# Attention scores: a projection without replicated weights, hi/lo rows stacked by DMA, score operands of 32 rows

## The chip, the cores and the metric

The kernel runs on one core of a Trainium2 chip. The metric is the device time of one execution in microseconds; the kernel before was timed in three runs. Every number below comes from these times or from one profiled execution.

## The reference, cut to what matters

One transformer block on x of shape (8, 256, 128), in float32: eight batches of 256 tokens, 16 heads of 8 features. `mod` gives shift, scale and gate vectors per batch.

```python
h = _layernorm(x, axis=-1) * (1 + ca) + sa
# _L0_attn_ref:
q = x @ w_q.T;  k = x @ w_k.T;  v = x @ w_v.T          # (B, S, 16, 8) after reshape
scores = jnp.einsum('bqhd,bkhd->bhqk', q, k) * 8 ** -0.5
weights = jax.nn.softmax(scores, axis=-1)
out = jnp.einsum('bhqk,bkhd->bqhd', weights, v)
x = x + ga * (concat @ w_o.T)
h = _layernorm(x, axis=-1) * (1 + cb) + sb
x = x + gb * _L0_ffn_ref(h, ...)                        # 8 routed experts, top 2, and a shared one
```

## The kernel before, in words

All products that need accuracy are made of float32r parts: a value is split into a high part and the rest (hi and lo), and `product` (L1060) sums hi*hi, lo*hi and hi*lo in three matmuls, L1062 to L1064.

The attention is a software pipeline over batches. `bodies` (L297) calls `body(b, par)` of every engine for b = -2 to 7; bodies 2 to 5 are two turns of a device loop of two bodies each, the others are unrolled. A body has 16 slots, one per head. In body b, PE makes the key scores of batch b (`scores_k`, head i in slot i, transposed scores that ACT exponentiates in `exps`), the query scores of batch b+1 (`scores_q`, from which DVE takes row maxima in `maximum`), and the projection of batch b+2 (`qk_step`). The maxima have to be subtracted before the exponential, and that is done inside the matmul of the key scores: the operands have extra rows that hold the negated maximum (hi and lo) on the query side and a one on the key side. Two PSUM banks each serve the query scores (S_BANK) and the key scores (ST_BANK), so PE may be two slots ahead of DVE and of ACT. The order in a slot and the slots of the other work are written out by hand: the tables `..._AT` (L50 to L77) give the slot at which each engine does a step, and each engine runs its list strictly in order, with semaphores between engines.

For the projection of a batch, the weights of q and k are laid out four times in `wrep` (`replicated`, L828), so that one product gives 128 rows for a group of four heads: for each head 8 rows for each of the combinations hi*hi, lo*hi and hi*lo, and 8 spare rows in which the maxima (rows 24 and 25 of 32) and ones sit. Per batch there are four steps of two products each, at slots 5, 8, 11 and 14; ACT copies a masked high part (`hi_part`, L515) and DVE subtracts it (`stacked`, L746), which leaves hi in some rows and lo in others, in `stage`. POOL then copies the query rows into `Qst` and writes the key rows four times into `Kx`, each time with the rows of one head kept and the others multiplied by zero (`copy_group`, L418). Because of these zeros a score matmul can use all 128 rows: the query scores of a slot are one matmul of 512 columns (two heads), the key scores two matmuls of 256 columns.

The maxima go through a transposition on PE (`maximaT`), a hi copy by ACT and a lo subtraction by DVE (`maxima_hi`, `maxima_lo`), and four DMAs of 4 KB per half batch into the rows of `Qst` (`maxima_rows`, L359, on the SP queue). Attended values (`attend`, L1135, 32 output columns per matmul, 16 matmuls per group of four heads) come at slots 5, 9, 13 and at slot 0 of the next body. The SP queue does nothing else in the bodies; the loads of all inputs are issued on it before them. After body 7 the feed-forward part follows (`chunk`), and its preparation for the first twelve tiles stands in the slots of body 7. POOL also splits the feed-forward weights (`split_w13`) between the copies.

## Time and profile before

| what | value |
|---|---|
| median of 3 runs | 362.74 us (362.5 to 363.11) |
| the profiled execution: its span, first to last instruction | 365.1 us |
| PE busy, of the span | 324.1 us, 89% |
| DVE, ACT, POOL busy | 79%, 62%, 52% |
| body -1 | 18.3 us |
| bodies 0 to 5 | 115.3 us |
| body 6 | 17.0 us |

The profiled execution has only its span as its own time, and that is 2.4 us above the median of the timed runs. Busy time says how long an engine had work in it; as matmuls overlap, a busy PE need not be at its peak, and the distance between the starts of two matmuls is the better price. PEclk is the granted TensorE clock as a share of 2.4 GHz.

### The profile page before, as it was taken

The page shows a single profiled execution, that of the slowest core. Times are in us where ns is not written, and L with a number is a line of the kernel's source. Part 1 is how long each engine was busy: PE and PEld are TensorE (multiplying, and loading weights), DVE is VectorE, ACT ScalarE, POOL GpSimd, SP SyncE. Part 2 cuts the span into 40 slices and gives each one's busy share as a digit, 9 for nine tenths or more (in the row PEclk, how much of TensorE's full clock was granted, in tenths as well). Part 3 has the DMA queues.
Part 4 walks back from the last instruction along what each step waited for, and adds up shares of the span by engine and source line. Part 5 has one row for each costly group of instructions (what it writes and reads, how often), then busy time and mean ns, then how long its engine had stood idle before and what let it go on. Part 6 is the DMA issues. An engine that isn't in the chain of part 4 may idle for free.

```text
span 365.1 us, 6669 instructions
## 1 busy us (share of the span) xinstructions
PE 324.1 (89%) x1948; PEld 238.8 (65%) x1948; DVE 289.1 (79%) x577; ACT 224.5 (62%) x413; POOL 191.0 (52%) x256
## 2 busy tenths in 40 slices
PE   2368898999999999999599998869999999999974
PEld 2355666777777786867387675646777777776741
DVE  2779767788888888887642689997899999998982
ACT  1444678787878778777794457562645545464441
POOL 2079927474645555578000044744557577666770
PEclk9978999999999999999885899996999999999995
DMA  6800000000000000000000051102112311121210
GB/s 194 322 7 0 4 3 4 4 2 5 4 2 4 2 2 2 1 4 3 4 0 0 7 115 53 55 17 79 35 57 86 85 52 64 59 85 57 77 38 30
DMA packets 8071, 14.81 MB, mean 41 GB/s; under 512 B 2008, under 2 KB 2400, under 8 KB 7920
## 3 DMA queue, kind: packets, MB, share of 16 engines
q1 hardware_dynamic: 8032, 14.51, 12.5%
q8 instruction: 11, 0.18, 0.2%
q14 instruction: 12, 0.10, 0.1%
q10 hardware_dynamic: 16, 0.02, 0.0%
HBM read 13.15 MB, written 1.11 MB: 39 GB/s over the span
## 4 chain that ended last, share of the span: by engine, by line
PE 72%; DVE 11%; ACT 6%; issue 5%; DMA 3%; POOL 1%; POOLq 1%; DVEq 0%; SPq 0%; ACTq 0%
PE bank L1062 12%; PE bank L1064 11%; PE bank L1063 11%; PE bank L1145 9%; PE bank L1117 7%; PE bank L1317 7%; PE bank L1131 7%; DVE M L762 3%; PE bank L1175 2%; DMA F<-in_wmod 1%; PE bank L1160 1%; DMA cwB<-cw_scratch 1%; DVE F L1034 1%; DVE st L799 1%; PE bank L1187 1%
## 5 line engine op out<-in xcount | busy, mean ns | idle before, releaser
L762 DVE TENSOR_REDUCE M<-bank 128x2 f32<-128x512 f32 x128 | 85.5, 683 | 16.0 <-PE bank L1117 15.4
L462 POOL TENSOR_TENSOR F<-F 128x512 f32<-128x512 f32 x35 | 45.6, 1303 | 91.4 <-DVE F L1034 91.4
L537 ACT ACTIVATE F<-bank 128x512 f32<-128x512 f32 x128 | 73.6, 600 | 12.3 <-PE bank L1131 10.8
L1062 PE MATMUL bank<-Kx,w13h 128*128 (+1 forms) x144 | 70.4, 489 | 0.5 <-DVE F L988 0.5
L1117 PE MATMUL bank<-Kx,Qst 128*128 128x512 f32 x128 | 58.8, 464 | 8.5 <-DVE M L762 5.9
L425 POOL TENSOR_SCALAR Kx<-stage,cols 128x256 fp32r<-128x256 f32 x128 | 60.2, 490 | 0.0
L644 ACT ACTIVATE F<-bank,b 128x512 f32<-128x512 f32 x36 | 24.8, 688 | 54.9 <-PE bank L1064 54.9
L1131 PE MATMUL bank<-Qst,Kx 128*128 128x256 f32 x256 | 53.6, 295 | 4.8 <-ACT F L537 4.8
L1064 PE MATMUL bank<-Kx,w13h 128*128 (+1 forms) x144 | 57.5, 400 | 0.0
L1063 PE MATMUL bank<-Kx,w13l 128*128 (+1 forms) x144 | 57.5, 399 | 0.0
L422 POOL TENSOR_TENSOR Qst<-stage,zcol 128x256 fp32r<-128x256 f32 x32 | 19.8, 620 | 70.7 <-DVE stage L752 58.6
L1131 PEld LDWEIGHTS bank<-Qst,Kx 128*128 128x128 f32 x256 | 48.3, 198 | 10.8 <-ACT F L537 5.5
L453 POOL TENSOR_TENSOR F<-F,cwB 128x512 f32<-128x512 f32 x32 | 46.6, 1456 | 1.2 <-DMA cwB<-cw_scratch 1.2
L1317 PE MATMUL bank<-F,w 128*128 128x512 f32 x72 | 39.9, 637 | 4.4 <-POOL F L462 3.5
L1062 PEld LDWEIGHTS bank<-Kx,w13h 128*128 128x128 f32 x144 | 27.8, 193 | 14.7 <-issue 8.3
L1145 PE MATMUL bank<-F,Vb 128*32 128x256 f32 x512 | 36.0, 401 | 1.0 <-ACT F L537 0.7
L1117 PEld LDWEIGHTS bank<-Kx,Qst 128*128 128x128 f32 x128 | 24.6, 193 | 18.1 <-DVE M L762 9.9
L1063 PEld LDWEIGHTS bank<-Kx,w13l 128*128 128x128 f32 x144 | 27.7, 193 | 12.2 <-issue 7.2
L520 ACT ACTIVATE hiS<-bank,cols 128x512 fp32r<-128x512 f32 x32 | 23.4, 733 | 16.6 <-PE bank L1064 14.8
L991 DVE TENSOR_SCALAR F<-F 128x512 f32<-128x512 f32 x36 | 32.4, 900 | 1.2
L979 DVE SCALAR_TENSOR_TENSOR F<-bank,b,F 128x512 f32<-128x512 f32 x36 | 26.7, 743 | 7.0 <-ACT F L644 6.9
L1064 PEld LDWEIGHTS bank<-Kx,w13h 128*128 128x128 f32 x144 | 27.6, 192 | 6.4
(139 smaller groups left out, 568.8 us busy)
## 6 DMA issues: line engine op xcount, KB each, us to landing
cwB<-cw_scratch SPq DMA_DIRECT2D x32, 256.0 KB, 3.2
F<-in_w SPq DMA_DIRECT2D x1, 2304.0 KB, 11.2
xs<-in_x SPq DMA_DIRECT2D x4, 256.0 KB, 4.8
Qst<-mhl SPq DMA_DIRECT2D x64, 4.0 KB
out_y<-ga_b SPq DMA_DIRECT2D x4, 256.0 KB
w<-in_w SPq DMA_DIRECT2D x1, 576.0 KB, 12.1
F<-in_wmod SPq DMA_DIRECT2D x1, 384.0 KB, 4.7
w<-in_w SPq DMA_DIRECT2D x1, 256.0 KB, 4.9
```

The lines of the kernel that those rows point to most:

```text
L425: last = pool.tensor_scalar(Kx[:, par, J * g + j, :], stage[:, 1, g, :].bitcast(fp32), cols[:, 3 + j:4 + j], 0.0, ALU.mult, ALU.add)
L453: pool.tensor_tensor(X[r], pg[r], cwB[:, r, :], ALU.mult).then_inc(x_ready, 1)
L462: pool.tensor_tensor(av[r], X[r], sg[r], ALU.mult).then_inc(a_ready, 1)
L537: act.activation(pt[i % PE_RING], bank[ST_BANK + i % 2][:], ACT.Exp, scale=SCALE)\
L762: dve.tensor_reduce(out=M[:, par, i % 2, 2 * (i // 2):2 * (i // 2) + 2], in_=bank[S_BANK + i % 2][:].rearrange("p (a k) -> p a k", a=2), a ...
L1062: pe.matmul(out, hi, rhi, start=True, stop=False)
L1063: pe.matmul(out, lo, rhi, start=False, stop=False)
L1064: return pe.matmul(out, hi, rlo, start=False, stop=True)
L1117: pe.matmul(bank[S_BANK + i % 2][:], Qst[par][:, g, qt * P:(qt + 1) * P], Kx[:, par, 2 * pair:2 * pair + 2, :].rearrange("p a b -> p (a b) ...
L1131: last = pe.matmul(bank[ST_BANK + h % 2][:, k * S:(k + 1) * S], Kx[:, par, h, k * P:(k + 1) * P], Qst[par][:, h // J, :], start=True, stop ...
L1145: last = pe.matmul(bank[PV_BANK][32 * j:32 * j + 32, (g % 2) * S:(g % 2 + 1) * S], V[par][:, k, h, :], pt[h % PE_RING][:, k * S:(k + 1) * ...
L1317: last = pe.matmul(bank[Y_BANK][:], w2[:, n, :], av[n % R], start=False, stop=n == NX - 1)
```

## The change

The projection uses the plain weights `w4h` and `w4l`: one step per batch of two products (q and k, 128 features each), at slot 6. ACT copies the high part of both, DVE subtracts the low part, into `qkhl`. SP then writes the four arrays (q hi, k hi, q lo, k lo) to a DRAM scratch and reads them back with five DMAs into `Qst` and `Kst`, which puts feature d of head j at partitions 32j + 4d + 0, 1, 2 as hi/hi, lo/hi and hi/lo; the fourth row is for maxima and ones. There are three such buffers (`RING`); before a buffer is used again, its fourth query rows are zeroed by a DMA from `zrows`. `Kx`, `stage`, `wrep` and the POOL copies are gone. A score matmul reads the 32 partitions of one head: a slot has two query score matmuls and two key score matmuls of 256 columns each, in alternating order, and the key scores' head is two further in its group of four than the query scores' head. POOL takes over the normalisation from ACT, h_lo, the residual add of batches 0 to 5 from DVE, and splits the maxima before their transposition; ACT copies them out. Bodies -2 prepares batches 0 and 1 (slots 6 and 14), body b prepares b + 2. All bodies are unrolled. Buffers of the feed-forward part no longer share memory with `Kx`, `stage` and `hiS`, and the slots of its preparation in body 7 are one later.

The diff, cut: of removed functions only the first line stands, as the kernel above has them.

```diff
-    QK_AT, QKB_AT = (5, 8, 11, 14), (5, 8, 11, 14)
-    HI_AT, STACK_AT = (5, 8, 11, 14), (6, 9, 12, 15)
+    QK_AT, HI_AT, LO_AT, SECOND = 6, 6, 7, 8
+    RING = 3
...
-    XNT_AT, H_AT, HL_AT = 2, 3, 3
+    XNT_AT, H_AT = 2, 3
     V_AT, V_OUT_AT = 10, 11
     ATTEND_AT, ATTEND_OUT_AT = (5, 9, 13), (5, 10, 14)
     FOURTH_AT, FOURTH_OUT_AT = 0, 1
-    MAXT1_AT, PARTS1_AT = 0, 1
-    MAXT0_AT, PARTS0_AT = 9, 11
+    MAXT1_AT, MAXT0_AT = 1, 10
     OT_AT, DIV_AT = (5, 7), (4, 8)
     CT_AT, CHI_AT, CLO_AT = 13, 13, 13
-    QK1_AT, STACK1_AT = (2, 4, 6, 8), (2, 4, 6, 8)
-    XNT1_AT, H1_AT, HL1_AT = 0, 0, 0
     STD_AT, RSTD_AT = 2, 4
     GUARD_AT, GAB_AT, GA_AT, GA_OUT_AT = 2, 9, 12, 14
-    MHI0_AT, MHI1_AT = 9, 0
-    X2T_AT, GATE_AT = (4, 6, 7), (8, 9, 11)
-    ROOT_AT, H2_AT, GEXP_AT = 1, (4, 6, 8), 12
-    VAR_AT, XN2_AT, H2L_AT = 1, (2, 3, 4), (6, 7, 8)
+    MOUT0_AT, MOUT1_AT = 10, 1
...
+    qkd = nc.dram_tensor("qk_scratch", (NB, 4, P, S), fp32, kind="Internal").ap()
...
-        wrep = [sb(f"wrep{n}", [P, 2, H, 4, HD], f32r) for n in range(2)]
...
-        hiS = [sb(f"hiS{n}", [P, 2, S], f32r) for n in range(2)]
-        stage = sb("stage", [P, 2, G, S], f32r)
-        Qst = [sb(f"Qst{n}", [P, G, S], f32r) for n in range(2)]
-        Kx = sb("Kx", [P, 2, H, S], f32r)
+        qkhl = sb("qkhl", [P, 2, 2, S], f32r)
+        QK = [sb(f"QK{n}", [P, 2, G, S], f32r) for n in range(RING)]
+        Qst, Kst = [[QK[n][:, k, :, :] for n in range(RING)] for k in range(2)]
+        zrows = sb("zrows", [P // 4, G, S])
...
         def bodies(e, body):
 
-            for b in range(-2, 2):
+            for b in range(-2, NB):
                 body(b, b % 2)
-            with e.Fori(0, (NB - 4) // 2) as i:
-                body(2 * i + 2, 0)
-                body(2 * i + 3, 1)
-            for b in range(NB - 2, NB):
...
+        def prepared(b):
+            return (0, 1) if b == -2 else (b + 2,) if 0 <= b < NB - 2 else ()
+        def prepared_at(b, i, at):
+            for n, p in enumerate(prepared(b)):
+                if i == at + SECOND * n:
+                    return p
+            return None
+        def rows_count(b):
+            return DMA * (5 + 6 * (b // RING))
+        def head_of(i):
+            return J * (i // J) + (i + 2) % J
+        def slot_of(h):
+            return J * (h // J) + (h + 2) % J
...
-            def maxima_rows(b, par, half):
...
+            def maxima_rows(b, half):
+                sp.wait_ge(m_out, 2 * b + half + 1)
                 for part in range(2):
                     for g2 in range(2):
-                        sp.dma_start(Qst[par][24 + part:P:32, 2 * half + g2, :].bitcast(fp32),
-                                    mhl[J * g2:J * g2 + J, half, part, :].bitcast(fp32)).then_inc(mrow[half], DMA)
+                        sp.dma_start(Qst[b % RING][4 * part + 3:P:32, 2 * half + g2, :].bitcast(fp32),
+                                    mrows[8 * part + J * g2:8 * part + J * g2 + J, half, :].bitcast(fp32))\
+                         .then_inc(mrow[half], DMA)
+            def score_rows(b):
+                n = b % RING
+                if b == 0:
+                    sp.wait_ge(rows_init, 2 * RING + 1)
+                if b >= RING:
+                    sp.wait_ge(st_mm, SLOTS * (b - RING + 1))
+                    sp.dma_start(Qst[n][3:P:4, :, :].bitcast(fp32), zrows[:]).then_inc(rows_in[n], DMA)
+                sp.wait_ge(lo_ready, b + 1)
+                sp.dma_start(qkd[b].rearrange("x p s -> p x s"),
+                            qkhl[:].bitcast(fp32).rearrange("p l a s -> p (l a) s")).then_inc(qk_out, DMA)
+                sp.wait_ge(qk_out, DMA * (b + 1))
+                sp.dma_start(QK[n][0:P:4, :, :, :].bitcast(fp32).rearrange("p a g s -> p (a g) s"),
+                            qkd[b, 0:2].rearrange("x (g i) s -> i (x g) s", g=G)).then_inc(rows_in[n], DMA)
+                for c, dst, x in ((1, Qst[n], 2), (1, Kst[n], 1), (2, Qst[n], 0), (2, Kst[n], 3)):
+                    sp.dma_start(dst[c:P:4, :, :].bitcast(fp32), qkd[b, x].rearrange("(g i) s -> i g s", g=G))\
+                     .then_inc(rows_in[n], DMA)
 
             def body(b, par):
                 if has(b, 0):
-                    maxima_rows(b, par, 1)
+                    maxima_rows(b, 1)
+                for p in prepared(b):
+                    score_rows(p)
                 if has(b, 1):
-                    maxima_rows(b + 1, 1 - par, 0)
+                    maxima_rows(b + 1, 0)
...
-            def copy_group(b, par, g, reuse):
...
+            def normalise(b):
+                if b == 0:
+                    pool.wait_ge(rstd_done, 1)
+                elif b == FIRST // TB:
+                    pool.wait_ge(rstd_done, 2)
+                if b > 0:
+                    pool.wait_ge(xnT_done, b)
+                for k in range(TB):
+                    t = TB * b + k
+                    last = pool.tensor_scalar(xn[:, k, :], xs[:, t, :], mv1[:, t, 0:1], rstd1[:, t:t + 1],
+                                              ALU.subtract, ALU.mult)
+                last.then_inc(xn_ready, 1)
+            def h_lo(b, par):
+                pool.wait_ge(h_ready, 2 * b + 2)
+                pool.tensor_tensor(hl[par][:], hf[:], hh[par][:].bitcast(fp32), ALU.subtract).then_inc(hl_ready, 1)
+            def maxima_split(b, par, half):
+                pool.wait_ge(max_done, SLOTS * b + 8 * half + 8)
+                if b > 0:
+                    pool.wait_ge(mT_done, 2 * (b - 1) + half + 1)
+                m = M[:, par, :, 8 * half:8 * half + 8]
+                pool.tensor_scalar(Mhl[:, half, :, 0, :], m, 1.0, 0.0, ALU.mult, ALU.add).then_inc(m_split, 1)
+                pool.wait_ge(m_split, 4 * b + 2 * half + 1)
+                pool.tensor_tensor(Mhl[:, half, :, 1, :], m, Mhl[:, half, :, 0, :].bitcast(fp32), ALU.subtract)\
+                 .then_inc(m_split, 1)
+            def residual_sum(b):
+                pool.wait_ge(rt_ready, b + 1)
+                xt = xs[:, TB * b:TB * b + TB, :]
+                pool.tensor_tensor(xt, rt[:], xt, ALU.add).then_inc(x2_ready, 1)
+            for n in range(RING):
+                pool.memset(Qst[n].bitcast(fp32), 0.0).then_inc(rows_init, 1)
+            pool.wait_ge(ones_done, 1)
+            pool.wait_ge(rows_init, RING + 1)
+            for n in range(RING):
+                pool.tensor_scalar(Kst[n], Qst[n].bitcast(fp32), ones_rows[:], 0.0,
+                                   ALU.add, ALU.add).then_inc(rows_init, 1)
 
             def body(b, par):
-                if has(b, 2):
-                    for g in range(G):
-                        copy_group(b + 2, par, g, has(b, 0))
-                if isinstance(b, int) and b == NB - 2:
-                    pool.wait_ge(copied, G * NB)
-                    pool.memset(cwT, 0.0).then_inc(cwT_zero, 1)
-                if isinstance(b, int):
-                    for n in {-2: (0, 1), -1: (2,), 0: (3,), 1: (4,), NB - 2: (5, 6), NB - 1: (7, 8)}[b]:
-                        split_w13(n)
+                if has(b, -2):
+                    residual_sum(b - 2)
+                if has(b, 0):
+                    maxima_split(b, par, 1)
+                for p in prepared(b):
+                    normalise(p)
+                    h_lo(p, p % 2)
+                if has(b, 1):
+                    maxima_split(b + 1, 1 - par, 0)
+                if b == -1:
+                    pool.memset(cwT[:], 0.0).then_inc(cwT_zero, 1)
+                for n in {-1: (0,), 0: (1,), 1: (2, 3), 2: (4,), 3: (5,), 4: (6,), 5: (7,), 6: (8,)}.get(b, ()):
...
-            def maxima_hi(b, half):
+            def maxima_out(b, half):
                 act.wait_ge(mT_done, 2 * b + half + 1)
-                if later(4 * DMA * b):
+                if b > 0:
                     act.wait_ge(mrow[half], 4 * DMA * b)
-                act.activation(mhl[:, half, 0, :], bank[T_BANK][0:8, 0:S], ACT.Identity).then_inc(m_split, 1)
+                act.activation(mrows[:, half, :], bank[T_BANK][0:16, 0:S], ACT.Identity).then_inc(m_out, 1)
...
-            def hi_part(b, n):
...
+            def hi_part(b):
+                act.wait_ge(qk_mm, b + 1)
+                if b > 0:
+                    act.wait_ge(qk_out, DMA * b)
+                act.activation(qkhl[:, 0, :, :], bank[A_BANK][:].rearrange("p (a b) -> p a b", a=2), ACT.Identity)\
                  .then_inc(hi_ready, 1)
...
+            dve.tensor_reduce(out=ones_rows[:], in_=ident[:].rearrange("p (j r) -> p j r", j=J)[:, :, 3:8:4], axis=AX.XY,
+                              op=ALU.add).then_inc(ones_done, 1)
...
-            def h_lo(b, par):
...
-            def stacked(b, n):
...
+            def lo_part(b):
+                dve.wait_ge(hi_ready, b + 1)
+                dve.tensor_tensor(qkhl[:, 1, :, :], bank[A_BANK][:].rearrange("p (a b) -> p a b", a=2),
+                                  qkhl[:, 0, :, :].bitcast(fp32), ALU.subtract).then_inc(lo_ready, 1)
...
-            def maxima_lo(b, half):
...
             def residual(b):
                 dve.wait_ge(o_mm, b + 1)
+                if b > 0:
+                    dve.wait_ge(x2_ready, b)
                 dve.tensor_tensor(rt[:], out_psum(b).rearrange("p (t d) -> p t d", t=TB),
                                 ga_b[:, bass.ds(b, 1), :].to_broadcast([P, TB, D]), ALU.mult)\
                  .then_inc(rt_ready, 1)
-                dve.wait_ge(rt_ready, b + 1)
-                xt = xs[:, bass.ds(TB * b, TB), :]
-                dve.tensor_tensor(xt, rt[:], xt, ALU.add).then_inc(x2_ready, 1)
+                if b >= NB - 2:
+                    dve.wait_ge(rt_ready, b + 1)
+                    xt = xs[:, TB * b:TB * b + TB, :]
+                    dve.tensor_tensor(xt, rt[:], xt, ALU.add).then_inc(x2_ready, 1)
...
-            def qk_step(b, par, n, k):
+            def qk_step(b, par):
 
                 pe.wait_ge(hl_ready, b + 1)
-                if k == 0 and not (isinstance(b, int) and b < 2):
-                    pe.wait_ge(stage_ready, 4 * b + n)
-                qk, half = n % 2, n // 2
-                g = 2 * half + k
-                wh = wrep[0][:, qk, J * g:J * g + J].rearrange("p h c d -> p (h c d)")
-                wl = wrep[1][:, qk, J * g:J * g + J].rearrange("p h c d -> p (h c d)")
-                last = product(a_bank(b, n)[:, k * S:(k + 1) * S], wh, wl, hh[par][:], hl[par][:])
-                if k == 1:
-                    last.then_inc(qk_mm, 1)
+                if b == 0:
+                    pe.wait_ge(wsplit, 2)
+                else:
+                    pe.wait_ge(lo_ready, b)
+                for qk in range(2):
+                    last = product(bank[A_BANK][:, qk * S:(qk + 1) * S], w4h[:, qk, :], w4l[:, qk, :],
+                                   hh[par][:], hl[par][:])
+                last.then_inc(qk_mm, 1)
...
-            def scores_q(b, par, i):
...
-            def scores_k(b, par, h):
...
+            def query_scores(b, i, qt):
+                g, r = i // J, slice(32 * (i % J), 32 * (i % J) + 32)
+                return pe.matmul(bank[S_BANK + i % 2][:, qt * S:(qt + 1) * S],
+                                 Qst[b % RING][r, g, qt * P:(qt + 1) * P], Kst[b % RING][r, g, :],
+                                 start=True, stop=True)
+            def key_scores(b, i, kt):
+                h = head_of(i)
+                g, r = h // J, slice(32 * (h % J), 32 * (h % J) + 32)
+                return pe.matmul(bank[ST_BANK + i % 2][:, kt * S:(kt + 1) * S],
+                                 Kst[b % RING][r, g, kt * P:(kt + 1) * P], Qst[b % RING][r, g, :],
+                                 start=True, stop=True)
+            def scores(b, i):
+                ahead, now = has(b, 1), has(b, 0)
+                if ahead:
+                    u = SLOTS * (b + 1) + i
+                    if i == 0:
+                        pe.wait_ge(rows_in[(b + 1) % RING], rows_count(b + 1))
+                    if u > 1:
+                        pe.wait_ge(max_done, u - 1)
+                    query_scores(b + 1, i, 0)
+                if now:
+                    u = SLOTS * b + i
+                    if i % (H // 2) == 0:
+                        pe.wait_ge(mrow[i // (H // 2)], 4 * DMA * (b + 1))
+                    if u == 0:
+                        pe.wait_ge(ga_ready, 2)
+                    if u > 1:
+                        pe.wait_ge(exp_done, u - 1)
+                    key_scores(b, i, 0)
+                if ahead:
+                    query_scores(b + 1, i, 1).then_inc(s_mm, 1)
+                if now:
+                    key_scores(b, i, 1).then_inc(st_mm, 1)
...
-            def maximaT(b, par, half):
...
+            def maximaT(b, half):
+                pe.wait_ge(m_split, 4 * b + 2 * half + 2)
                 if half == 1:
-                    pe.wait_ge(m_split, 4 * b + 2)
-                    if later(b - 1):
+                    pe.wait_ge(m_out, 2 * b + 1)
+                    if b > 1:
                         pe.wait_ge(ccl_ready, b - 1)
-                elif not (isinstance(b, int) and b == 0):
-                    pe.wait_ge(m_split, 4 * b)
+                elif b > 0:
+                    pe.wait_ge(m_out, 2 * b)
                 for k in range(TB):
-                    last = pe.transpose(bank[T_BANK][0:8, k * P:(k + 1) * P],
-                                       M[:, par, k, 8 * half:8 * half + 8], ident[:])
+                    last = pe.transpose(bank[T_BANK][0:16, k * P:(k + 1) * P],
+                                       Mhl[:, half, k, :, :].bitcast(fp32).rearrange("p a h -> p (a h)"), ident[:])
                 last.then_inc(mT_done, 1)
```

## Rows read from the trace of the kernel before

**Rows 1.** The page, part 1: busy time, share and instructions of each engine.

```profile
PE 324.1 (89%) x1948; PEld 238.8 (65%) x1948; DVE 289.1 (79%) x577; ACT 224.5 (62%) x413; POOL 191.0 (52%) x256
```

**Rows 2.** Stretches: window, us, busy of PE PEld DVE ACT POOL, clock, DMA, GB/s.

```profile
23.00:41.30 18.30, 15.19 (x67) 10.86 (x67) 15.23 (x36) 7.49 (x15) 18.13 (x34) 0.81 0.00 1
41.30:156.60 115.30, 110.19 (x952) 85.40 (x952) 93.94 (x180) 93.51 (x188) 62.73 (x122) 1.00 0.01 3
156.60:173.60 17.00, 16.19 (x140) 11.73 (x140) 13.73 (x29) 11.89 (x26) 14.35 (x19) 1.00 0.01 3
```

**Rows 3.** Timeline of PE, body 3, slots 0 to 6: start, us, instruction, [idle, releaser].

```profile
98.27 0.45 PE L1117 MATMUL bank<-Kx,Qst 128*128 128x512 f32 x1
...
102.69 0.50 PE L1117 MATMUL bank<-Kx,Qst 128*128 128x512 f32 x1 [0.56 <-DVE M L762]
...
104.49 0.38 PE L1062 MATMUL bank<-hh,wrep 128*128 128x256 f32 x1
...
104.95 0.28 PE L1062 MATMUL bank<-hh,wrep 128*128 128x256 f32 x1
105.06 0.28 PE L1063 MATMUL bank<-hh,wrep 128*128 128x256 f32 x1
...
105.39 1.07 PE L1145 MATMUL bank<-F,Vb 128*32 128x256 f32 x16
106.39 0.50 PE L1117 MATMUL bank<-Kx,Qst 128*128 128x512 f32 x1
106.73 0.40 PE L1131 MATMUL bank<-Qst,Kx 128*128 128x256 f32 x2
106.96 0.40 PE L1117 MATMUL bank<-Kx,Qst 128*128 128x512 f32 x1
```

**Rows 4.** Timeline of PE, two slots back to back, and slot 7 of body 6.

```profile
113.16 0.40 PE L1117 MATMUL bank<-Kx,Qst 128*128 128x512 f32 x1
...
113.63 0.40 PE L1117 MATMUL bank<-Kx,Qst 128*128 128x512 f32 x1
...
164.33 0.39 PE L1117 MATMUL bank<-Kx,Qst 128*128 128x512 f32 x1
```

**Rows 5.** Timeline of DVE (two maxima), then groups by line: count, busy, mean ns.

```profile
121.50 1.26 DVE L762 TENSOR_REDUCE M<-bank 128x2 f32<-128x512 f32 x2
...
L520 ACT ACTIVATE hiS<-bank,cols 128x512 fp32r<-128x512 f32 x32 | 23.4, 733 | 16.6 <-PE bank L1064 14.8
...
L752 DVE TENSOR_TENSOR stage<-bank,hiS 128x512 fp32r<-128x512 f32 x32 | 21.8, 683 | 2.6 <-ACT hiS L520 2.5
...
L768 DVE TENSOR_TENSOR mhl<-bank,mhl 8x256 fp32r<-8x256 f32 x16 | 6.5, 404 | 1.3 <-ACT mhl L502 1.3
```

**Rows 6.** DMAs: a store on the chain, loads to landing, issue on SP (min/median/max ns).

```profile
208.57 2.35 DMA cw_scratch<-stage
...
F<-in_w SPq DMA_DIRECT2D x1, 2304.0 KB, 11.2
...
DMA to landing us min/median/max: 3.0/3.2/5.8
...
L363 SPq DMA_DIRECT2D Qst<-mhl x64: 497/497/632, 38.0 to 177.9; - x64
```

The third of these rows is that of the 32 loads `cwB<-cw_scratch`, 256 KB each.

**Rows 7.** The start: timeline, and two groups of POOL.

```profile
8.15 0.42 DVE L724 CAST w4h<-w 128x512 fp32r<-128x512 f32 x1
...
12.58 0.88 ACT L494 ACTIVATE xn<-xs,shift,rstd 128x128 f32<-128x128 f32 x2 [1.20 <-DVE mod L740]
...
23.02 0.58 PE L1117 MATMUL bank<-Kx,Qst 128*128 128x512 f32 x1 [2.26 <-POOL Kx L425]
...
L425 POOL TENSOR_SCALAR Kx<-stage,cols 128x256 fp32r<-128x256 f32 x128 | 60.2, 490 | 0.0
...
L413 POOL TENSOR_SCALAR w13h<-F 128x512 fp32r<-128x512 f32 x9 | 5.9, 660 | 0.0
```

**Rows 8.** A stretch of body 7, columns as in rows 2.

```profile
192.00:195.00 3.00, 3.00 (x16) 3.00 (x15) 0.14 (x1) 1.36 (x3) 0.00 (x0) 0.50 0.00 0
```

196 lines of the change are left out of this document (49 added, 147 removed).

## The prediction, made before the changed kernel ran

> **What bounds the kernel now.** I read the page's busy line first [rows 1]: PE is busy 89% of the span, DVE 79%, ACT 62%, POOL 52%. These are averages over stages, so the second view is the table by stretches [rows 2], cut where a batch's query scores begin. A "body" is one turn of the loop over batches: it computes the key scores of batch b, the query scores of b+1 and the projections of b+2. The stretch 23.0 to 41.3 is body -1, the next one bodies 0 to 5 together (115.3 us, 19.2 each), then body 6 (17.0 us, no projection in it). After 173.6 come body 7 and the feed-forward part, whose instructions the diff does not touch except for a later slot here and there. The reader should see two things in [rows 2]: in body -1 POOL is busy 18.13 of 18.30 us, so the copies into Qst and Kx bound it; in bodies 0 to 5 PE is busy 110.2 of 115.3 us, so PE in program order sets the pace, with DVE at 81% as the engine it now and then waits for (0.56 us before 102.69 in [rows 3]). The third view is PE in time order [rows 3, 4]; from the distance between starts, not from the modelled durations, come the true prices: a score slot back to back costs 0.47 us for 1024 columns (113.16 to 113.63 [rows 4]), so a pass of 256 columns 0.117 us (104.95 to 105.06 shows one), sixteen attend matmuls 1.00 us.
>
> **The change, term by term, for one body (0 to 5).**
>
> PE. The projection falls from 24 passes of 256 columns (4 steps of 6) to 6. 18 x 0.117 = 2.1 us less. A score slot was 512 + 256 + 256 columns in three matmuls; it is now four of 256, the same 1024 columns. If the array does them one behind the other, the slot stays at 0.47 us. There is no row with operands of 32 partitions. The nearest are the attends: operands 32 columns wide, 16 in 1.00 us, 0.0625 us each [rows 3] against 0.117 for a full pass of the same 256 columns, so matmuls in different strips of the array do overlap there. Bounds for a slot: 4 x 0.0625 = 0.25 to 4 x 0.117 = 0.47 us. But DVE needs about 0.6 us per slot (two maxima in 1.26 us, the second at 0.58 after the first [rows 5]), so only slots with other PE work gain: about eight, up to 0.22 each, 1.8 us. Against it, a change between strips and the whole array costs: the slot behind an attend takes 0.57 us (106.39 to 106.96) where it takes 0.47 elsewhere, and the excess lies ahead of its second matmul (0.34, 106.39 to 106.73). That is 0.1 us per change, now at some 12 more places a body: +1.1 us, or nothing if the 32-row form does not behave so. I take both halves, net zero to -0.7.
>
> The Trainium skill ("TensorEngine Tiling (Array Packing)", Key Properties) says that changing the tiling mode drains TensorE. The trace agrees with its direction by the 0.1 us just read; by it the sum is the 1.1 us that I have put against the overlap.
>
> DVE loses two maxima_lo (0.81) and three of four 0.68 us subtractions (2.05) [rows 5], besides one h_lo and one residual add: over 3 of the 15.7 us a body of [rows 2]. ACT loses three of four hi copies, 2.2 us, and two normalisations, and gets back nothing. POOL loses the copies, nearly all of its 10.5 us a body [rows 2], and gets two normalisations, h_lo, a residual add and four small splits, at 0.49 a piece for 256 columns [rows 7] under 4 us. All of that lies beside PE. What the path gets of it is the 0.56 us wait.
>
> What the body would take if nothing else stood in the way is read from body 6, which has no projection: 17.0 us, plus one projection (0.90 with its change of form, 104.49 to 105.39) and one pair of transposes (about 0.15, estimated from the 0.117 of a longer pass), less a DVE wait like the 0.56 us: 17.5, with the overlap 16.6 or so.
>
> **The new wait.** The rows that the scores read no longer come from a POOL copy but over DMA through DRAM, and they are needed at slot 0 of the next body (the first query score waits on rows_in, the first key score on mrow). The projection now stands at slot 6. Time from slot 0 to lo_ready: slots 0 to 5 took 98.27 to 106.39 = 8.12 us in [rows 3]; less the step in it (0.90) and the DVE wait (0.56) is 6.66; plus the scores of slot 6 (0.57, 106.39 to 106.96), the projection 0.9, hi 0.8 and lo 0.8 (0.73 and 0.68 in [rows 5], each some 0.1 behind its releaser) is 9.7. With the changes of form 10.2, with overlap 8.5. I take 9.2.
> Then the chain on SP. (1) 512 KB go to DRAM. A store of 48 KB lands in 2.35 us [rows 6]. 464 KB more at the 200 GB/s (2304 KB in 11.2 us) to 80 GB/s (256 KB in 3.2 us, fixed part included) of the load rows is 2.3 to 5.8; the first row holds the same fixed part and is the nearer one in size and in having the queue to itself, and some of its time is latency too: I take 3.5 us in all (bounds 2.35 and 8). (2) Five loads, 768 KB. Issue at about 0.47 each (0.497 for the maxima), so the last starts 1.9 us in; a 256 KB load lands in 3.0 to 5.8 us. 4.8 us, bounds 3.9 and 7.7. (3) The same queue then carries the four maxima DMAs of half 0, which were issued freely before: behind five issues (2.35 us) four more at 0.497, the last starts at 3.5 + 2.35 + 1.6 = 7.4 us, and 4 KB land in no more than the 2.35 us of the 48 KB store; 1.9 is my estimate. That is 9.3 us after lo_ready, later than the rows (8.3). I take 9.3, bounds 7.3 and 12.
> Slots 7 to 15 give cover of 164.33 to 173.60 = 9.3 us less the 1.6 for hi and lo, 7.7 us [rows 4]. So PE stands still for 1 to 2 us at each slot 0, and the body is not the sum of an engine but 9.2 + 9.3 = 18.5 us. Of the 1.7 to 2.6 us that PE alone would give (19.2 less 17.5 or 16.6), 0.7 arrives: 6 x (19.2 - 18.5) = 4.3 us. What is queued behind the waiting matmul is everything PE does; DVE and ACT run dry behind it.
>
> **Body 6** has no chain to wait for at its end: -0.7 us (the DVE wait). **Start.** Before, the first score is at 23.02, 9.6 us behind the end of its normalisation (12.58 + 0.88) [rows 7], and POOL's copies of the first group, five instructions of 0.49 or more, are the last of it. After, POOL first fills three 128x1024 Kst buffers with a tensor_scalar that waits for the ones (behind the w4h cast at 8.57): 0.66 per 512 gives 4.0 us, 0.49 per 256 gives 5.9; it ends at 12.8 to 14.7. Then it normalises, at most 0.49 each: done at 14.5, 1 us later. From there 9.6 less the copies (2.5) and less one of the two steps of hi and lo that the first group needs today (1.4) is 5.7: lo is ready at 20.2, the rows 8.3 us later at 28.5, 5.5 us after today's first score. Body -1 loses its POOL bound: DVE had 15.2 us in it, of which some 5 go (six or so subtractions of 0.68, the small ones), and with PE at 0.81 of its clock it makes 12 to 13 us instead of 18.3. Body 0 then starts at 41 as today: 0 +- 3 us. The unrolled loop, the larger rings and the feed-forward part I set at 0: what is unrolled is 19 us long, and a loop's branch is a small part of that.
>
> Sum against the span: 365.1 - 4.3 - 0.7 = 360.1. The runs shown have a median of 362.7, 2.4 under the profiled span, so 357.7, said as 358.
>
> **Rivals.** (A) Slower: the DMA chain is longer than its cover by more than PE saves. Place: slot 0 of bodies 0 to 5. It decides from 19.2 - 9.2 = 10.0 us; each microsecond above costs 6. At 11.2 us (3.5, then the last load starting 1.9 later and landing in the 5.8 of the slowest load row): 6 x 20.4 = 122.4, +7.1, start +1.9, body 6 -0.7: 371. For it: 1 KB pieces, 1.3 MB a body, where all DMA of bodies 0 to 5 is 3 GB/s today [rows 2]. Against it: the queues carry nothing else then.
> (B) Chain at 7.3 us or less and the strips overlap: the body is PE's 16.6 us. 6 x 2.6 = 15.6, body 6 -1.5, start -1: 345. For it: the attends' 0.0625 us. Against it: four issues of 0.497 and five before them alone are 4.4 us of that chain.
> The Trainium skill ("TensorE: Matmul & The Clock Gate", Part 3, Measured speedup vs the span model) gives 3.07x for four row tiles. By it a slot comes near 0.25 us, and where the chain holds the body, only T = 8.5 remains of it, some 4 us in all; no row here has such a form.
> (C) The granted clock falls to 1.2 GHz in the bodies, as at 192 to 195 (0.50) after the gate's 8-column matmuls and a wait [rows 8]: PE busy 18.4 us a body nearly doubles where it is dense, at least +7 us a body, 400 and more. Against it: body -1, with its gaps, still shows 0.81.
>
> **Chances.** Forecast (chain 8.3 to 10.2, 352 to 364) 0.45; A 0.27; B 0.20; C 0.05; something flat 0.03. The measurement can tell 0.2%, 0.7 us, from no change. Faster: B and most of the forecast, 0.60. Same 0.06. Slower: A, C and an edge of the forecast, 0.34. Range 344 to 371: it cuts off C and the worse half of A.
>
> **What would show it.** PE idle before the first score of each body, released by a Qst DMA, 1 to 2 us: right; none: B; 3 or more: A. Body length 18.5. From the last lo subtraction of a body to the next first key score 9.3 us. The first query score 1 us or so ahead of the first key score, as mrow comes last. A slot inside dense PE work at 0.47 (no overlap) or toward 0.25. First score at 28.5. PEclk below 1.0 in bodies: C. The forecast is wrong above all if the store and load pair lands in under 6 us or over 10.

## The result and the profile after

The changed kernel takes 411.9 us (median of 4 runs, 408.1 to 414.3) against 362.9 us before: a ratio of 1.130, 95% interval 1.122 to 1.138. The forecast was 358 us with a range of 344 to 371. The profiled execution has a span of 409.0 us against 365.1, 43.9 us more. (Kernels whose granted clock falls scatter far more from run to run than the others, so below a time is the median of all runs, a ratio is of undisturbed runs alone, and where a profiled execution lies off its kernel's median the text says so.)

The page's busy lines of the changed kernel and the row of the granted clock (tenths of full speed, 40 slices of the span) come first. They answer to [rows 1]:

```profile
PE 337.3 (82%) x1932; PEld 221.7 (54%) x1932; DVE 261.1 (64%) x514; ACT 201.0 (49%) x373; POOL 155.8 (38%) x164
...
PEclk9999955577595975857597757999899999999996
```

The clock row of the kernel before:

```profile
PEclk9978999999999999999885899996999999999995
```

Every engine but PE has less to do, as foreseen: DVE 28 us less, ACT 23, POOL 35. PE has 16 matmuls fewer and 13 us more of busy time. The clock row tells why. Before, the loop over the batches ran at full clock. After, from the sixth slice (about 51 us, where body 0 begins) to the 25th it stands between 5 and 9, most often at 5 or 7. The 9s ahead of it are not a full clock: the trace has no record of the clock before its first rise, and the row counts such time as full. Matmuls of 128 columns in body -1 start 0.21 us apart (44.88 to 45.09) where they start 0.11 apart at full clock (115.05 to 115.16), and the first record, a rise, is at 49.4; in the kernel before it is at 19.9.

The stretches of the changed kernel, columns as in [rows 2]: body 0, bodies 2 to 6, then body 7 to the start of the feed-forward part.

```profile
52.00:72.70 20.70, 18.06 (x126) 10.36 (x130) 10.23 (x16) 11.33 (x23) 5.02 (x9) 0.52 0.20 66
...
97.10:122.10 25.00, 20.30 (x162) 12.10 (x162) 13.07 (x25) 12.71 (x27) 6.42 (x13) 0.71 0.19 60
122.10:145.80 23.70, 19.80 (x162) 11.69 (x162) 13.07 (x25) 12.71 (x27) 4.90 (x9) 0.73 0.20 63
145.80:170.80 25.00, 21.82 (x163) 13.04 (x163) 12.63 (x24) 12.75 (x27) 5.54 (x10) 0.66 0.19 61
170.80:193.90 23.10, 21.04 (x163) 12.47 (x162) 13.36 (x26) 12.79 (x28) 5.74 (x10) 0.68 0.21 64
193.90:215.20 21.30, 18.51 (x155) 10.68 (x154) 12.22 (x24) 11.26 (x24) 3.42 (x7) 0.71 0.01 3
```

Bodies 2 to 5, which took 18.7 to 19.5 us, now take 23.1 to 25.0, with a mean clock of 0.66 to 0.73 in place of 1.00. Body 6 waits for no score rows and issues no projection; it went from 17.0 us [rows 2] to 21.3, again at 0.71. The 43.9 us lie as follows. Body 0 starts at 52.0 in place of 41.3: 10.7. Bodies 0 to 5 take 141.9 in place of 115.3: 26.6. Body 6: 4.3. Everything behind it: 2.3.

PE in time order in body 2 of the changed kernel (start, us, instruction, [idle before, releaser]) answers to [rows 3]:

```profile
97.12 0.53 PE L1113 MATMUL bank<-QK 32*128 32x256 f32 x1 [1.00 <-DMA QK<-qk_scratch]
98.59 0.58 PE L1121 MATMUL bank<-QK 32*128 32x256 f32 x1 [0.94 <-DMA QK<-mrows]
...
99.31 1.93 PE L1159 MATMUL bank<-F,Vb 128*32 128x256 f32 x16
101.18 0.58 PE L1113 MATMUL bank<-QK 32*128 32x256 f32 x1
...
110.38 0.41 PE L1068 MATMUL bank<-hh,w4l 128*128 128x256 f32 x1
110.59 0.40 PE L1069 MATMUL bank<-hl,w4h 128*128 128x256 f32 x1
...
112.30 0.38 PE L1113 MATMUL bank<-QK 32*128 32x256 f32 x1
112.30 0.38 PE L1121 MATMUL bank<-QK 32*128 32x256 f32 x1
112.52 0.28 PE L1113 MATMUL bank<-QK 32*128 32x256 f32 x1
...
112.57 0.38 PE L1113 MATMUL bank<-QK 32*128 32x256 f32 x1
113.00 1.07 PE L1159 MATMUL bank<-F,Vb 128*32 128x256 f32 x16
114.00 0.38 PE L1113 MATMUL bank<-QK 32*128 32x256 f32 x1
```

Three readings. The two waits of slot 0 are there, 1.00 and 0.94 us, released by the DMAs that were named. The same sixteen attend matmuls take 1.87 us at 99.31 and 1.00 at 113.00, and a full pass of 256 columns 0.21 (110.38 to 110.59) where it took 0.117: that is the clock at 1.2 GHz and at 2.4 GHz within one body. And the query and the key matmul of a slot do start in the same moment (112.30, 112.30), so the strips overlap: two slots back to back lie 0.27 us apart (112.30 to 112.57), where they lay 0.47 apart [rows 4]. That is not yet the price of a slot, as two slots in a row use four different strips and overlap as well: the two, with the change to the attends behind them, take 0.70 us (112.30 to 113.00), and elsewhere two slots start 0.02 us apart (118.45 and 118.47).

SP's issues in the changed kernel between body 2's lo half and body 3 (start, us, instruction):

```profile
113.14 0.36 SPq L387 DMA_DIRECT2D qk_scratch<-qkhl  x1
116.72 0.62 SPq L390 DMA_DIRECT2D QK<-qk_scratch  x1
117.38 2.93 SPq L393 DMA_DIRECT2D QK<-qk_scratch  x4
120.37 2.23 SPq L375 DMA_DIRECT2D QK<-mrows  x4
```

The lo half ends at 113.11. The first query score of body 3 starts at 122.14, 9.0 us later, the first key score at 123.75, 10.6 us later.

The start of the changed kernel, on POOL and on PE:

```profile
8.83 11.08 POOL L487 TENSOR_SCALAR QK<-QK,ones_rows 128x1024 fp32r<-128x1024 f32 x3 [2.44 <-DVE ones_rows L770]
19.89 1.58 POOL L459 TENSOR_SCALAR xn<-xs,mv,rstd 128x128 f32<-128x128 f32 x2
...
35.58 0.80 PE L1113 MATMUL bank<-QK 32*128 32x256 f32 x4 [5.48 <-DMA QK<-qk_scratch]
```

The fill of the three Kst buffers takes 11.08 us, 3.7 each, and the first normalisation waits behind it. The first score is at 35.58; it was at 23.02 [rows 7].

So two theories stood for the clock, and both fit the profile. **F (form):** matmuls on 32 rows do not keep the granted clock up, whether PE waits or not. **S (stall):** the new pauses at slot 0 let it fall. Beside them stood the question what the change would give at full clock.

### The profile page after: what moved, and what is told of

Read it like the earlier page. It is cut to its first block, busy times and chain, and to the rows that moved or that the text cites. A ratio compares the mean times of both kernels' runs of the same rounds, so it can differ in the third digit from the quotient of the medians.

```text
span 409.0 us, 5990 instructions
## 1 busy us (share of the span) xinstructions
PE 337.3 (82%) x1932; PEld 221.7 (54%) x1932; DVE 261.1 (64%) x514; ACT 201.0 (49%) x373; POOL 155.8 (38%) x164
## 4 chain that ended last, share of the span: by engine, by line
PE 55%; DVE 13%; DMA 8%; issue 7%; SPq 6%; POOL 5%; ACT 4%; POOLq 1%; ACTq 0%; DVEq 0%
PE bank L1113 9%; PE bank L1159 8%; PE bank L1067 8%; PE bank L1069 7%; PE bank L1068 7%; PE bank L1323 6%; DMA qk_scratch<-qkhl 5%; SPq L393 3%; DVE M L790 3%; POOL QK L487 3%; PE bank L1121 2%; DMA QK<-mrows 2%; PE bank L1189 2%; SPq L375 2%; DVE F L1039 2%
## 5 line engine op out<-in xcount | busy, mean ns | idle before, releaser
L1113 PE MATMUL bank<-QK 32*128 32x256 f32 x256 | 69.8, 426 | 22.1 <-DVE M L790 12.8
L1121 PE MATMUL bank<-QK 32*128 32x256 f32 x256 | 66.4, 416 | 9.1 <-ACT F L585 4.9
L1113 PEld LDWEIGHTS bank<-QK 32*128 32x128 f32 x256 | 43.8, 253 | 54.7 <-DVE M L790 28.3
L1067 PE MATMUL bank<-H2h,w13h 128*128 (+1 forms) x144 | 70.3, 488 | 0.1
L1069 PE MATMUL bank<-H2l,w13h 128*128 (+1 forms) x144 | 57.3, 398 | 0.0
L1068 PE MATMUL bank<-H2h,w13l 128*128 (+1 forms) x144 | 56.9, 395 | 0.0
L688 ACT ACTIVATE F<-bank,b 128x512 f32<-128x512 f32 x36 | 24.8, 689 | 54.1 <-PE bank L1069 54.0
L1121 PEld LDWEIGHTS bank<-QK 32*128 32x128 f32 x256 | 42.4, 249 | 12.6 <-DMA QK<-mrows 5.6
L1067 PEld LDWEIGHTS bank<-H2h,w13h 128*128 128x128 f32 x144 | 27.8, 193 | 13.9 <-issue 8.3
L1068 PEld LDWEIGHTS bank<-H2h,w13l 128*128 128x128 f32 x144 | 27.7, 192 | 11.9 <-issue 7.2
L1069 PEld LDWEIGHTS bank<-H2l,w13h 128*128 128x128 f32 x144 | 27.5, 191 | 6.3
L984 DVE SCALAR_TENSOR_TENSOR F<-bank,b,F 128x512 f32<-128x512 f32 x36 | 26.7, 742 | 5.9 <-ACT F L688 5.9
L697 ACT ACTIVATE F<-bank,b 128x512 f32<-128x512 f32 x36 | 24.7, 687 | 7.2 <-PE bank L1069 6.7
L993 DVE SCALAR_TENSOR_TENSOR F<-bank,b,F 128x512 f32<-128x512 f32 x36 | 26.8, 744 | 0.0
```

Source lines behind the costliest of these rows:

```text
L1067: pe.matmul(out, hi, rhi, start=True, stop=False)
L1068: pe.matmul(out, lo, rhi, start=False, stop=False)
L1069: return pe.matmul(out, hi, rlo, start=False, stop=True)
L1113: return pe.matmul(bank[S_BANK + i % 2][:, qt * S:(qt + 1) * S], Qst[b % RING][r, g, qt * P:(qt + 1) * P], Kst[b % RING][r, g, :], start=T ...
L1121: return pe.matmul(bank[ST_BANK + i % 2][:, kt * S:(kt + 1) * S], Kst[b % RING][r, g, kt * P:(kt + 1) * P], Qst[b % RING][r, g, :], start= ...
```

## Experiments

**1. The form alone, in the kernel before.** Both kernels keep the projection, the copies and the queues of before. The slot becomes four matmuls of 256 columns, query and key alternating, the key scores' head two further as in the change, on 32 rows or on all 128. The rows that b_form128 adds hold zeros in `Kx`.

```
+ r  = slice(32*(h % J), 32*(h % J) + 32)      # b_form32;  slice(0, P) in b_form128
- pe.matmul(bank[S_BANK..], Qst[..][:, g, ..], Kx[:, .., 2*pair:2*pair+2, :])
+ pe.matmul(bank[S_BANK..], Qst[..][r, g, ..], Kx[r, .., i, :])      # and the key pair likewise
```

> The kernel before with one thing of the change: the score matmuls read the 32 partitions of one head (four of 256 columns a slot, query and key scores alternating, the key scores' head two further), on the operands that POOL copies as before; no rows over DMA, so no new wait at slot 0. Theory F (form: score matmuls on 32 rows do not keep the granted clock up): clock in bodies 0 to 5 at 0.8 or less, bodies over 20.5 us, time 372 or more. Theory S (stall: it is the wait for the DMAs at slot 0 that drops the clock): clock stays at 1.00, a slot in dense PE work takes about 0.27 us as in the changed kernel at full clock, time 355 to 364.

> As the kernel with 32-row score operands on the basis of before, with the same four matmuls of 256 columns in the same order, but each reading all 128 partitions (zeros in those of the other heads). Both theories: clock 1.00, bodies within 0.4 us of 19.2, time 361 to 367. Only the number of rows differs from its twin.

Measured: b_form32 396.4 us, ratio 1.090 [1.086, 1.094]; b_form128 365.8 us, ratio 1.002 [0.998, 1.007]. The order of the matmuls and their division into four cost nothing that the times can tell, at most 0.7% by the interval. The 32 rows alone cost 31 us, in a kernel with no new DMA and no new wait. The end of body -1 with bodies 0 and 1, then bodies 4, 5 and 6 of b_form32:

```profile
41.00:97.50 56.50, 50.64 (x358) 32.95 (x357) 32.95 (x57) 33.19 (x66) 21.60 (x41) 0.67 0.01 2
...
138.90:160.80 21.90, 21.16 (x183) 13.93 (x182) 16.51 (x34) 15.84 (x33) 9.87 (x20) 0.84 0.01 2
160.80:180.00 19.20, 18.12 (x183) 11.90 (x182) 16.18 (x33) 15.68 (x33) 10.09 (x20) 1.00 0.01 2
180.00:202.60 22.60, 20.46 (x155) 11.58 (x154) 13.75 (x28) 11.48 (x25) 14.32 (x19) 0.62 0.01 3
```

and one body of b_form128 (its profiled execution is 6.5 us over the median; the bodies are at full clock all the same):

```profile
104.50:124.30 19.80, 19.21 (x183) 15.50 (x182) 16.51 (x33) 15.87 (x33) 9.87 (x20) 1.00 0.01 2
```

The one body of b_form32 at a full clock also prices the overlap: 19.2 us, where the body before took 19.4 and the full-row twin 19.7. So even where the clock holds, the narrow rows give 0.2 us a body against the kernel before, 0.5 against the twin. F holds in its direction and its time; its clock of 0.8 or less came in body 0 alone (0.52), and bodies 1 to 4 stand at 0.82 to 0.92. The added rows do no work on values, since they are zeros, and they hold the clock all the same: what counts is the rows that a matmul takes, not what stands in them.

**2. The rows of the changed kernel widened.** The same one edit in the kernel after: `slice(32*..)` becomes `slice(0, P)` for both operands, so that a score adds in what the other rows hold; the exponent is scaled by 0.001.

> The changed kernel with all 128 partitions in each score matmul (a score is then the sum over four heads, and the exponential gets a scale of 0.001 of the real one, so this part is not the reference's); DMA chain and its wait stay. Theory F: clock 0.95 or more in bodies 0 to 5 and bodies of 18.5 to 19.5, time 368 to 380 (the late start of body 0, +10.7 us, stays). Theory S: the clock falls behind each wait as in the changed kernel, bodies of 22 us or more, time over 395.

Measured 387.3 us, ratio 1.066 [1.061, 1.070], so 24.6 us of the 49 lost come back with the full rows. The bodies are at 0.85 to 1.00 (bodies 3 and 5):

```profile
113.80:136.50 22.70, 20.22 (x162) 15.26 (x162) 13.05 (x25) 12.77 (x27) 5.33 (x10) 0.85 0.21 66
...
158.40:179.00 20.60, 18.01 (x162) 13.63 (x162) 13.10 (x25) 12.51 (x27) 5.79 (x11) 1.00 0.23 72
```

Neither theory's numbers came. F had asked for bodies under 19.5 us at 0.95 or more, S for 22 us or more throughout. With full rows and the pauses of slot 0 still there, bodies 1 to 4 stand at 0.85 to 0.92. In experiment 8 the pauses are shorter and five bodies of six are at 1.00. That points to the pauses: they cost some of the clock too, on top of the rows.

**3. The stall taken away, the narrow rows kept.** The store and the loads of batches 3 to 7 are left out, and the later scores use the rows of earlier batches.

> The changed kernel without the store to DRAM and the loads of rows for batches 3 to 7: their scores read the rows of batch 0, 1 or 2 that lie in the ring (this part is left out); only the 4 KB DMAs of the maxima stay. No wait for rows at slot 0. Theory F: clock in bodies 2 to 5 stays near 0.66, bodies of 21 us or more, time 395 or more. Theory S: clock 1.00, bodies near 16.6 us, time 355 to 370.

Measured 402.9 us, ratio 1.109 [1.103, 1.114]: 9 us better than the changed kernel, while the clock stays low.

```profile
96.10:116.50 20.40, 17.39 (x163) 10.76 (x162) 12.99 (x26) 12.58 (x28) 5.71 (x10) 0.83 0.01 3
157.00:182.00 25.00, 22.20 (x163) 13.21 (x163) 13.33 (x27) 12.64 (x28) 5.71 (x10) 0.60 0.01 2
```

The first row is body 2, and bodies 3 and 4 are like it (20.4 and 20.5 us at 0.83): 3.3 to 4.6 us under the changed kernel's, and better than F had said (21 us at 0.66). The second row is body 5, without any wait for a DMA, at 0.60. So the pauses have a share in the loss, and S alone does not carry it.

**4. Few rows, or two matmuls side by side?** b_form32 changes both at once: with two row strips at work together the array is also done sooner. This kernel gives the two matmuls of a slot the same rows.

```
  def head_of(i):
-     return J * (i // J) + (i + 2) % J
+     return i
```

> The kernel before with the score matmuls on 32 partitions, as in b_form32, but the query and the key matmuls of a slot take the same 32 rows (no two of them side by side). b_form32 measured 396.4 with a granted clock of 0.85, its twin on 128 partitions 365.8. Theory F1 (it is the few rows of each matmul that let the granted clock fall): clock below 0.9 again, time 380 to 405. Theory F2 (it is that two matmuls run side by side, so that the array is done sooner and idles more): clock near 1.00 in the bodies, time 362 to 370.

Measured 432.0 us, ratio 1.168 [1.151, 1.184], worse than b_form32, and outside both brackets on the slow side. Two bodies:

```profile
101.50:136.50 35.00, 34.91 (x181) 24.14 (x180) 17.10 (x33) 17.11 (x35) 11.74 (x23) 0.51 0.01 2
...
162.40:183.70 21.30, 20.68 (x182) 14.91 (x180) 16.39 (x33) 15.84 (x33) 9.82 (x20) 1.00 0.01 2
```

The first row is the strongest one of this study: PE is busy 34.91 of 35.00 us, and the granted clock is 0.51. No pause is there to be blamed: the view of PE's waits has none between 101.5 and 136.5, and from 101.9 the clock stays at 1.2 GHz for 47.8 us with PE busy for 47.63 of them. The Trainium skill ("TensorE: Matmul & The Clock Gate", HAM oscillation — how this bites in real kernels) explains a falling clock in a kernel by DMA waits between groups of matmuls; here the same fall comes with no wait at all. The second row prices the overlap against narrow rows without it: 21.3 us against 19.2, 2.1 us a body. What that overlap buys is what the narrow form costs first, since a slot of four full-row matmuls takes 0.47 (123.19 to 123.66 in b_form128) and one of four narrow ones without overlap 0.66 (172.10 to 172.76).

**5. Half the rows.** As b_form32, with strips of 64 rows (the masked keys leave one head of two).

> The kernel before with the score matmuls on 64 partitions (two heads, of which the masked keys leave one), four of 256 columns to a slot as in b_form32 (396.4, clock 0.85) and b_form128 (365.8, clock 1.00 in the bodies). Theory F (the fewer rows a matmul uses, the less it holds the granted clock): in between, 368 to 392, with some bodies at 1.00 and some below 0.9. Rival: anything under the full array is alike, 390 to 400; or 64 rows already hold the clock, 363 to 368.

Measured 381.8 us, ratio 1.045 [1.039, 1.051], in between: 1.090, 1.045, 1.002 for 32, 64 and 128 rows. The end of body -1 with bodies 0 and 1, then bodies 2 and 3 (its profiled execution is 7 us over the median):

```profile
41.00:89.40 48.40, 44.13 (x355) 30.14 (x355) 32.52 (x57) 32.98 (x66) 21.47 (x41) 0.84 0.01 3
89.40:109.10 19.70, 18.92 (x181) 12.70 (x180) 16.49 (x34) 15.74 (x33) 11.87 (x22) 1.00 0.02 4
109.10:130.10 21.00, 20.10 (x182) 13.34 (x182) 16.34 (x34) 15.76 (x33) 10.07 (x20) 0.92 0.01 2
```

This also bears on a rival that no run takes apart: that it is the many changes between strips and the whole array that let the clock fall. b_form64 has as many of them as b_form32 and loses half as much, so they can't be all of it.

**6. The pauses taken away in the complete kernel.** First the start alone is mended (memsets of 1.0 for the `tensor_scalar` fill), then the projection and its halves are moved one slot ahead as well.

```
- pool.tensor_scalar(Kst[n], Qst[n].bitcast(fp32), ones_rows[:], 0.0, ALU.add, ALU.add)
+ pool.memset(Kst[n].bitcast(fp32), 1.0)
- QK_AT, HI_AT, LO_AT, SECOND = 6, 6, 7, 8
+ QK_AT, HI_AT, LO_AT, SECOND = 5, 5, 6, 8          # a_fast_q5 only
```

> The kernel after with Kst filled by three memsets of 1.0 ahead of the loads in place of three tensor_scalar that add a column of ones (11.1 us on GpSimd, 8.83 to 19.91). Theory: these stand in front of the first normalise, so the first query score moves from 35.6 to 26 to 30, body 0 from 52.0 to 43 to 46, and the time from 411.9 to 402 to 407. Rival: the start waits for something else by then (statistics, the parameters of the normalisation, the first DMAs), and the time falls by under 3 us. The granted clock of the later bodies stays at 0.66 to 0.75 by either.

> a_fastinit (402.8) with the projection, its hi and its lo half one slot earlier (5, 5, 6 for 6, 6, 7). Theory F: the pauses at slot 0 (0.9 to 1.8 us, twice) go for the most part, but the bodies stay at a clock of 0.65 to 0.8: 396 to 403. Theory S: with the pauses gone the clock returns, bodies at 0.9 or more, 370 to 390.

a_fastinit: 402.8 us, ratio 1.104 [1.092, 1.115]. The three memsets take 2.72 us, the first score is at 28.20, and the first key score, with which body 0 starts, at 45.33 in place of 52.00: 6.7 us back. (The expectation of a_warm_b0 below has 43.2, which is a place inside body -1.) a_fast_q5: 404.5 us, ratio 1.112 [1.105, 1.119], no better than a_fastinit; its profiled execution took 398.0. Its waits of PE over bodies 3 to 5 (113 to 186 us: us in total, times, longest), ahead of them a body of the same kernel:

```profile
113.40:137.40 24.00, 20.13 (x163) 12.23 (x163) 12.84 (x26) 12.72 (x27) 5.70 (x10) 0.72 0.20 63
...
PE bank L1118 <- DMA QK<-mrows: 3.3, 3, 1.2
...
PE bank L1110 <- DMA QK<-qk_scratch: 0.5, 1, 0.5
```

The wait for the score rows is all but gone (0.5 us once in three bodies), that for the maxima rows is left (about 1.1 us a body), and the clock is 0.72 as before. A body still takes 24 us. Theory S gave 370 to 390 us and failed; F's clock came, its time (396 to 403) was just missed.

**7. Work added to hold the clock.** If it is the work of the whole array that holds the clock, then more of it must bring the clock back, although TensorE has more to do. Each added matmul takes all 128 rows and 256 columns, and nobody reads its result. In a_warm and a_warm2 they begin in body -1, in the other two in body 0; in the slot behind the projection (8, or 7) PE also waits for the lo half before them. a_warm keeps the slow fill of the start.

```
  scores(b, i)
+ if i in WARM:      # slots 0 to 4 and 8 to 15; 1 to 4, 7, 8, 10, 12, 14 in a_fast_q5_warm
+     for _ in range(n):                         # n = 1 in a_warm, 2 in the other three
+         pe.matmul(bank[A_BANK][:, 0:S], w4h[:, 0, :], w4h[:, 2:4, :]..., start=True, stop=True)
```

> The kernel after with one more matmul per slot (all 128 rows, 256 columns, into the projection's bank while that is free; its output is read by nobody) in slots 0 to 4 and 8 to 15 of the bodies. If the granted clock follows what the whole array does (theory F), the added work raises it: clock of bodies 1 to 6 at 0.85 to 1.00, time 380 to 400 in spite of 13 more matmuls per body. If the clock follows the pauses at slot 0 (theory S), it stays at 0.65 to 0.75, the added matmuls cost 13 x 0.21 us a body, and the time is 412 to 435.

> a_warm with two such matmuls per slot and the fast fill of a_fastinit. Theory F: the clock of bodies 1 to 6 is at 0.95 to 1.00, time 365 to 385. Theory S: clock 0.65 to 0.75, time 405 to 440.

> a_warm2 (412, bodies 2 to 5 at a granted clock of 1.00 and 21.4 us) without the added matmuls of body -1, where they stood on the path (28.1 to about 60 in place of 28.2 to 43.2). Theory F: the added matmuls hold the clock of the bodies again, each 21 to 22 us at 1.00; 382 to 394. Rival: the clock held only because it was never let fall ahead of body 0; then bodies at 0.7 and over 24 us, 410 or more.

> a_fast_q5 with two added matmuls in nine slots of a body (1 to 4, 7, 8, 10, 12, 14) in place of thirteen. Theory F: they cost 9 x 0.43 = 3.9 us of TensorE a body at full clock; if they still hold the clock, a body is 19 to 20.5 us and the time 365 to 380; if nine slots are too few, the clock is 0.7 to 0.9, bodies over 23 us, 395 to 415.

One matmul per slot failed: 434 us (421 to 468); in its profile, a run of 441, bodies 0 to 5 are at 0.53, 0.50, 0.75, 0.74, 0.92 and 0.54. F had said 380 to 400 us for it, S 412 to 435. Two per slot did what F foretold of the clock, once it was up, and not of the time. The first row is a body of a_warm2, the second one of a_fast_q5_warm, which has two in nine slots; the third is the start of that kernel, from 1.6 us before body 0 to 4 us before its end:

```profile
124.00:145.40 21.40, 20.93 (x189) 13.91 (x188) 13.48 (x25) 13.19 (x27) 5.72 (x10) 1.00 0.22 70
```

```profile
116.70:137.30 20.60, 18.80 (x183) 12.25 (x182) 13.36 (x26) 13.00 (x27) 5.74 (x10) 1.00 0.23 74
...
43.00:66.00 23.00, 20.59 (x126) 13.27 (x122) 10.85 (x17) 12.16 (x24) 5.02 (x9) 0.63 0.18 59
```

With 26 and 18 matmuls more to do, a body is 1.7 to 3.8 us shorter than without them (23.1 to 24.9 in a_fastinit; 22.7 to 24.4 for bodies 2 to 5 of a_fast_q5), and the four bodies from 96.10 to 178.47 in a_fast_q5_warm each take 20.59 or 20.60. The whole kernels gained less, and all three missed F's times. a_warm2 takes 412 us (404 to 424; profiled at 405). Its body -1 takes 26.1 us (28.09 to 54.17) where a_fastinit needs 17.1 (28.20 to 45.33), and its body 0 another 27: the clock does not rise before 75.3. The first two rows below are from ahead of the rise, and the third, for comparison, is the same pair of added matmuls behind it. The 1.00 of the first line is time without a record, as in the result; the pair's 0.79 us against 0.50 tells the clock.

```profile
45.00:60.00 15.00, 15.00 (x59) 11.34 (x58) 4.89 (x8) 4.53 (x7) 1.99 (x4) 1.00 0.00 1
...
54.89 0.79 PE L1256 MATMUL bank<-w4h 128*128 128x256 f32 x2
...
124.40 0.50 PE L1256 MATMUL bank<-w4h 128*128 128x256 f32 x2
```

So the added work held a clock that was up, but for 47 us (28.1 to 75.3) it did not bring it up, with PE busy for 15.00 of the 15.00 us shown. a_warm_b0, without the added matmuls of body -1, takes 414 (398 to 417; profiled at 412). Its bodies 0 and 1 are at 0.53 and 0.76, and behind them one body of 28.0 us at 0.76 stands between others of 21.4 at 1.00, so that the same stream of instructions holds the clock in one body and loses it in another. a_fast_q5_warm takes 393.6 (profiled at 390.3), ratio 1.080 [1.073, 1.086], the best form with narrow rows, still 8% slower than before; its bodies 0 and 1 take 25.7 and 25.8 us, at 0.59 and 0.75.

**8. What is left at full rows.** The two repairs of experiment 6 on a_rows128, then the reloading taken away too (as in 3).

> The kernel after with its score matmuls on all 128 rows (what a row holds of other heads is added in, and the exponent is scaled by 0.001, so it computes other scores), with the fast fill of Kst and with the projection one slot earlier. a_rows128 alone measured 387.3. Theory C (the rest of the loss is the start and the chain through DRAM that paces a body): first score at 28 (8 earlier), pauses at slot 0 under 0.5, bodies 18.5 to 20 at a clock of 0.95 to 1.00, 358 to 372. Theory K (the clock falls also in this kernel, for its six projection matmuls where the kernel before had 24): bodies over 20.5 at 0.9 or less, 376 to 384.

> a_rows128_fast_q5 without the store and the loads of batches 3 to 7 (their scores use old operands), so that no body waits for the chain. Theory C: bodies 15 to 17.5 at a clock of 0.95 to 1.00, 345 to 355. Theory K: bodies 18 to 22 at 0.6 to 0.9, 360 to 380.

a_rows128_fast_q5: 372.8 us, ratio 1.023 [1.016, 1.030]. a_rows128_noreload: 369.2 us, ratio 1.012 [1.006, 1.017]. A body of each, in this order:

```profile
82.20:101.90 19.70, 18.35 (x164) 13.71 (x164) 13.02 (x26) 12.72 (x28) 5.73 (x10) 1.00 0.25 76
```

```profile
121.70:141.40 19.70, 17.87 (x165) 13.53 (x164) 13.00 (x26) 12.78 (x28) 5.72 (x10) 1.00 0.01 4
```

Theory C was right that the start and the chain were most of the rest (14.5 us of the 23), and that the clock holds, in five bodies of six (the sixth is at 0.92); its time for the first kernel (358 to 372) was missed by 0.8 us, and the pauses for the maxima rows are up to 1.2 us and not under 0.5. Theory K's times for the second kernel came (369.2 and 19.7 us), but not its cause, a clock of 0.6 to 0.9. Theory C was wrong on what the chain hides: without any reload the body still takes 19.7 us at full clock, not 15 to 17.5. PE's waits in that body say why:

```profile
125.35 0.44 PE L1085 MATMUL bank<-ident,xn 128*128 128x128 f32 x2 [0.60 <-POOL xn L463]
126.93 0.39 PE L1114 MATMUL bank<-QK 128*128 128x256 f32 x1 [0.19 <-DVE M L791]
128.06 0.63 PE L1190 MATMUL bank<-ident,OT 128*128 128x128 f32 x4 [0.40 <-ACT hh L563]
133.17 0.39 PE L1114 MATMUL bank<-QK 128*128 128x256 f32 x1 [0.46 <-DVE M L791]
137.61 0.39 PE L1114 MATMUL bank<-QK 128*128 128x256 f32 x1 [0.18 <-DVE M L791]
```

They are 1.83 us, in every such body: the normalised tiles, which POOL now makes behind the residual add and the splits (0.60), ACT's high part of h, `hh` (0.40), and DVE's maxima (0.83). PE's own work fell by only 0.9 us, 17.87 against the 18.77 of body 3 in the kernel before, whose row follows. b_form128, with the old projection and the slot of four matmuls, is busy 19.21 us: the new slot at full rows takes back 0.4 of what the projection gives.

```profile
98.30:117.70 19.40, 18.77 (x166) 14.55 (x165) 16.35 (x34) 15.69 (x33) 9.88 (x20) 1.00 0.01 3
```

So the gain of the projection went into waits and into the new slot. That the waits had been covered by the projection's own matmuls before is the likely reading; no run shows it apart.

**The ladder.** Each step by its ratio to the kernel before, in runs of its own chip: after 1.130; full rows 1.066; the start and one slot of the chain mended 1.023; no reload 1.012. So of 49 us, taken away in this order, about half is the narrow rows, a third the start with the late chain (and the clock that their pauses cost), about 4 us the rest of the chain, and about 4 us remain. None of these kernels beats the kernel before.

## Why the prediction was wrong

**The step that failed first: the clock.** The prediction's body was a sum of durations read at full clock. The runs showed a mean of 0.67 over bodies 0 to 5 in its place, 23.7 us a body for the 18.5 said. Rival C, the granted clock falling to 1.2 GHz in the bodies, was on the list with 0.05, priced at "400 and more", and it is what came: 412. Its size is in part luck. C had at least 7 us a body; bodies 0 to 5 took 4.4 us each more than before, and 10.7 us of the loss lie ahead of body 0, which C did not count. What spoke against it, body -1 with gaps and still 0.81, was the wrong witness twice. The 0.81 is a mean, and the fall is in it, right behind PE's wait of 2.26 us [rows 7]:

```profile
23.30:30.10 6.80, 6.28 (x20) 4.42 (x18) 4.96 (x12) 2.39 (x5) 6.80 (x15) 0.50 0.00 1
```

And that stretch has only full-row score matmuls, while the change altered what the matmuls use of the array. The row that bore on it stood in [rows 8]: narrow matmuls, PE busy 3.00 of 3.00 us and the clock at 0.50. It was read as the effect of 8-column matmuls and a wait, something apart from the bodies. What it said was that a busy PE is no guard of its clock; 32-row matmuls are another form that uses little of the array, and experiment 4 shows that the wait isn't needed. In the kernel before itself, the fall that [rows 8] lies in comes at 190.6, behind some twenty 8-column matmuls and with PE busy for 3.10 of the 3.10 us ahead of it (187.5 to 190.6).

**The overlap.** The mechanism was right, and the net size lies inside what was said: "zero to -0.7" a body, measured -0.2 in the one body of b_form32 at full clock (19.2 against 19.4), and -0.5 against its full-row twin. A slot among full-row work takes 0.43 (123.97 to 124.40 in a_warm2) where it took 0.47. A change between a strip and the whole array costs the 0.1 us that was taken: in b_form32_same, where the four matmuls of a slot follow one another in one strip, their starts lie 0.22, 0.12 and 0.12 apart, and the full-row matmul behind them comes 0.20 later (172.10 to 172.76). The Trainium skill ("TensorEngine Tiling (Array Packing)", Key Properties) has the drain at a change of tiling mode, and these distances agree with it. The row that the prediction read the 0.1 from did not single it out, though: the first score matmul of a slot takes 0.33 or 0.34 us also behind full-row transposes (101.39 to 101.72 in the kernel before) and behind another slot (103.28 to 103.62). And the prediction's 0.25 us for a slot by the factor of 3.07 is a slip, as 0.47 divided by 3.07 is 0.15.

**The chain.** Predicted: 8.3 us from the lo half to the rows, 9.3 to the first key score. Measured: 9.0 and 10.6. The store was right (3.5 said; 113.14 to 116.72 is 3.58). The issues of the four 128 KB loads take 0.73 each and that of the 256 KB one 0.62, where 0.47 was taken: 3.6 us in place of 2.35 for the five. The maxima DMAs behind them are 0.56 each for 0.497. Inside the bounds (7.3 to 12), and a miss of 1.3 us.

**T, from slot 0 to the lo half.** 9.2 said, 16.0 measured in the changed kernel (97.12 to 113.11). Most of the difference is the clock: the two attends ahead of the projection alone take 1.7 us more at 1.2 GHz. In a_rows128's body at full clock it is 11.7 (158.37 to 170.07), of which 1.47 lie between the first query and the first key score of slot 0: the sum began at the query score, but PE's order holds everything else behind the later wait for the maxima rows. The rest, 10.2, is 0.5 over the 9.7 that the prediction had without overlap and without changes of form, which is the sum that fits full rows. Where the 0.5 lies is not shown. From the lo half to the next first key score it is 10.3 (170.07 to 180.41), which makes 20.6 us from key score to key score.

**PE's body alone.** 17.5 us said, 19.7 measured at full clock with full rows and no reload, as much as in b_form128 with the old projection. The waits were set at zero on the ground that one DVE wait goes; instead those for POOL's tiles and for hh came and DVE's stayed, 1.83 us in all, and PE's work fell 0.9 us where 2.1 were counted. Moving the normalisation to POOL was booked as "beside PE". It is not: the two tiles take 1.58 us there (at most 0.98 said) behind an add of 0.73, and slot 2 waits for them. So with full rows at full clock the change gives nothing even without the chain. Narrow rows would take off some 0.5 us a body by the twins of experiment 1; that leaves 19.2, by estimate, where rival B had 16.6. No run had narrow rows, a full clock and no added work at once.

**The start.** 28.5 said for the first score, 35.58 measured. The fill is the mis-sized term: 4.0 to 5.9 us scaled from 512 columns (0.66) and from 256 (0.49), measured 11.08, 3.7 for each 1024 columns. From the end of the normalisation (21.47) to the lo half (27.29) it is 5.8, for 5.7 said; from there to the score 8.3, for 8.3 said. With the fill out of the way the first score is at 28.20. Body -1 took 17.1 us in that kernel, 16.4 in the changed one, for 12 to 13 said "with PE at 0.81 of its clock". PE had half of it for nearly the whole body: the first rise is at 49.4 in the changed kernel and at 43.6 in a_fastinit.

**What stood as written.** The pauses at slot 0 are where they were said to be, 1.9 us for 1 to 2 said (1.00 and 0.94), and 2.8 at the start of body 3 (1.79 and 1.03); DVE and ACT lost what was counted, and POOL kept 5 to 6 us a body where under 4 was said, a split of feed-forward weights included; from body 7 on the time is 2.3 us longer, so the unrolled loop, the buffers and the feed-forward part did next to nothing. Rival A's mechanism, the chain longer than its cover, was also there. None of it decides at 1.13.

**What stays open.** Why one body of a kernel holds its clock and the next one, with the same instructions, loses it was not settled. The runs show only what shifts the balance: the rows per matmul, the pauses at slot 0, and added full-row work. Why few rows let the clock fall is not shown, and neither is the share of the changes between strips and the whole array. Whether the first fall at body 0 comes from body -1's gaps was not tried apart.

## What to carry to other kernels

Before narrowing the operands of matmuls in a kernel that runs at full clock, ask what will hold the clock afterwards, and look for any stretch of the trace in which matmuls that use little of the array already stand: its granted clock, at a full busy share, is the warning. Where the trace has no record of the clock, take the distance between two like matmuls in its place. A step that frees the pacing engine gives only what the next waits leave, so walk the program order of that engine once with the freed time taken out and see who is late at each place. And a fill that runs once can cost as much as a body if it stands ahead of the first instruction of the chain: size it at its own shape, or use a memset.

## What the runs showed of the hardware that was not expected

- TensorE can be busy without a pause and be granted half its clock: 34.91 of 35.00 us busy at 0.51 with 32-row score matmuls, and 1.00 with full rows (18.77 of 19.40 us busy before). The time follows the rows: ratio 1.090, 1.045 and 1.002 for 32, 64 and 128.
- Added useless work can make a body shorter: 26 full-row matmuls more, 21.4 us in place of 23 to 25. The same added work did not bring up a clock that was down: PE was busy 15.00 of 15.00 us (45 to 60 in a_warm2) at half pace, and the rise came at 75.3.
- Two 32-row matmuls in different strips start in the same moment and overlap fully; in the same strip a slot of four takes 0.66 us, more than four full-row matmuls (0.47).
- A `tensor_scalar` with a per-partition operand on GpSimd took 3.7 us for 1024 columns, a memset of the same size 0.91; two tiles of 128 columns normalised with two such operands 1.58.
